# First expert products of the second layer as three fp32r products of split operands, with new orders of work

**Profile.** The page is one execution under the profiler, slowest core; times in us unless marked ns, Lnnn a source line. Parts: engine busy times, 40 slices in busy tenths (PEclk is TensorE's granted clock), DMA queues, the critical chain, the costliest instruction groups (busy, mean ns, idle before and its releaser), DMA issues.

```text
span 155.1 us, 4150 instructions; the slowest of 8 cores (150.3 to 155.1 us)
## 1 busy us (share of the span) xinstructions
PE 146.4 (94%) x1316; PEld 98.7 (64%) x1316; DVE 113.8 (73%) x326; ACT 94.4 (61%) x225; POOL 61.8 (40%) x116
## 2 busy tenths in 40 slices
PE   6969899999999999999999999999999999999881
PEld 3546678667666566657876776666856565765551
DVE  4568499998989896823989957888889685830633
ACT  1332646435867457986853236877868874876940
POOL 7650014799962330330595631034753401040070
PEclk9995999999999999999999659999999999999999
DMA  7880059940970000000440000082000000000001
GB/s 151 205 276 40 11 55 123 263 104 0 292 254 8 0 2 4 0 2 22 129 125 0 4 0 0 5 190 82 4 2 0 4 2 0 0 4 0 4 0 68
DMA packets 6435, 9.45 MB, mean 61 GB/s; under 512 B 744, under 2 KB 5512, under 8 KB 6160
## 3 DMA queue, kind: packets, MB, share of 16 engines
q1 hardware_dynamic: 6192, 9.01, 23.3%
q10 hardware_dynamic: 224, 0.18, 0.4%
HBM read 8.90 MB, written 0.29 MB: 59 GB/s over the span
## 4 chain that ended last, share of the span: by engine, by line
PE 78%; DVE 6%; DMA 5%; ACT 5%; issue 2%; SPq 1%; ACTq 0%; DVEq 0%
PE bank L926 15%; PE bank L891 11%; PE bank L908 10%; PE bank L985 10%; PE bank L976 9%; PE bank L968 6%; DMA in_gatev_s<-in_gatev 5%; ACT probs L1058 2%; PE bank L866 2%; PE bank L899 2%; PE bank L838 2%; PE bank L935 2%; PE bank L828 2%; PE bank L847 2%; PE bank L878 1%
## 5 line engine op out<-in xcount | busy, mean ns | idle before, releaser
L1058 ACT ACTIVATE probs<-bank 128x512 f32<-128x512 f32 (+1 forms) x112 | 55.9, 572 | 19.6 <-PE bank L908 17.9
L891 PE MATMUL bank<-k_rows,q_rows 32*128 32x256 f32 (+3 forms) x160 | 30.6, 374 | 0.5 <-DVE piece_max L1258 0.2
L926 PE MATMUL bank<-probs,v_ext 128*32 128x256 f32 (+1 forms) x448 | 27.2, 369 | 0.5 <-ACT probs L1058 0.4
L1269 DVE TENSOR_REDUCE row_max<-bank 128x1 f32<-128x512 f32 x32 | 20.5, 684 | 5.4 <-PE bank L891 5.2
L1258 DVE TENSOR_REDUCE piece_max<-bank 128x2 f32<-128x512 f32 x32 | 20.4, 684 | 4.5 <-PE bank L891 4.5
L908 PE MATMUL bank<-q_maxed,k_rows 32*128 32x256 f32 (+1 forms) x224 | 23.6, 318 | 0.0
L908 PEld LDWEIGHTS bank<-q_maxed,k_rows 32*128 32x128 f32 x224 | 15.9, 187 | 10.7 <-issue 8.9
L891 PEld LDWEIGHTS bank<-k_rows,q_rows 32*128 32x128 f32 x160 | 17.0, 186 | 6.1 <-issue 4.5
L1266 DVE CUSTOM_DVE_ANT_0 bank<-bank,in_second_s 128x512 f32<-128x512 f32 (+1 forms) x32 | 19.4, 645 | 1.1 <-PE bank L891 1.1
L926 PEld LDWEIGHTS bank<-probs,v_ext 128*32 128x32 f32 x448 | 12.1, 109 | 11.0 <-issue 2.0
L976 PE MATMUL bank<-xnT,in_w_s 128*128 128x256 f32 x64 | 18.4, 394 | 0.0
(11 more groups left out here) (157 smaller groups left out, 255.2 us busy)
## 6 DMA issues: line engine op xcount, KB each, us to landing
spread<-expert_rows SPq DMA_DIRECT2D x32, 128.0 KB, 6.5
in_w_s<-in_w SPq DMA_DIRECT2D x2, 1024.0 KB, 8.6
in_second_s<-in_second SPq DMA_DIRECT2D x1, 645.5 KB, 10.0
in_rope_s<-in_rope SPq DMA_DIRECT2D x1, 512.0 KB, 6.4
in_expert_s<-in_expert SPq DMA_DIRECT2D x1, 512.0 KB, 10.8
in_qk_s<-in_qk SPq DMA_DIRECT2D x1, 256.0 KB, 3.0
in_pick_s<-in_pick SPq DMA_DIRECT2D x1, 256.0 KB, 6.7
out<-x_in SPq DMA_DIRECT2D x2, 128.0 KB, 1.7
```

The costliest lines, as they stand in the source:

```text
L891: mm = pe.matmul(bank[:, c:c + keys.stop - keys.start], q_rows[l][rows, g, P * qb:P * qb + P], k_rows[l][rows, g, keys], start=not over_ma ...
L926: mm = pe.matmul(bank[ROWS * m:ROWS * m + ROWS, HCOLS - n:HCOLS], v_ext[l][:, kb, MEMBERS * g + m, :], probs_of(l, g, t)[:, i, m, c:c + n] ...
L1058: nc.scalar.activation(probs_of(l, g, t)[:, i, m, 0:n], W.bank(step)[:, 0:n], ACT.Exp, scale=1.0 / SQRT_DK)\
L1269: ins = dve.tensor_reduce(most, scores, AX.X, ALU.max)
```

**Timings so far.**

| | before |
|---|---|
| measured, median of 3 | 155.7 us (155.35 to 155.95) |
| the profiled execution's own time | 156.9 us |
| its span, slowest core (core 5) | 155.1 us, mean granted clock 0.967 |
| spans of the other cores | 150.3 to 153.3 us, clock 0.978 to 1.000 |
| TensorE busy | 146.4 us (94%) |
| VectorE busy | 113.8 us (73%) |
| ScalarE busy | 94.4 us (61%) |
| GpSimd busy | 61.8 us (40%) |

**Computes.**

```python
x = L0_attn_x                                   # (8, 512, 128)
xn = _layernorm(x, axis=-1)
s = _L0_attn_ref(xn, ...)                       # 16 heads of 8, RoPE, causal
g = _silu(_L0_ffn_ref(xn, gate_w, expert_w))    # top-1 of 8 experts
x = x + s * g
xn = _layernorm(x, axis=-1)
s = _L1_attn_ref(xn, ..., slopes)               # 16 heads of 8, ALiBi, not causal
g = _silu(_L1_ffn_ref(xn, Wg, W1, W2))
x = x + s * g

def _L1_ffn_ref(x, Wg, W1, W2):                 # 8 experts, top 2, F = 256
    ...
    h = jax.nn.relu(jnp.einsum('nd,edf->enf', xt, W1))   # the products that change
    y = jnp.einsum('enf,efd->end', h, W2)
    out = jnp.einsum('ne,end->nd', combine, y)
```

**Change tried.** The w1 matrix (128 x 2048) is split on the chip, in four pieces of 512 columns: ScalarE rounds a piece to fp32r into `w1_hi`, GpSimd writes the rest into `w1_lo`. These lie in the first layer's `q_rows` and `k_rows`. The transposed tokens of each half are split in the same way, by ScalarE and VectorE from PSUM, into two groups of the first layer's `q_maxed`; the PSUM bank of the transpose is now freed by VectorE's subtraction. Each `h` then consists of three fp32r products that add up in one bank: high x high, high x low, low x high (`TERMS`), in place of one fp32 product. All numbers of `RANK` are new, so the orders of all engines are new; their table is cut here.

```diff
--- before.py
+++ after.py
@@ -38,6 +38,7 @@
 HALF = NBLK // 2
 HCOLS = SEQ // 2
 HID, OSB = 14, 4
+PIECES = 4
 PROBS = 2
 
 
@@ -145,20 +146,21 @@
 FILL_PAUSE, MOST_FILL = 0.008, 0.6
 SLACK = {PE: 0.11, ACT_E: 0.0, DVE: 0.0, POOL: 0.083, SP: 0.0}
 RANK = {
...
-    "st": (-97979.88, -50831.52), "pv": (-286622.0, 18041.93), "oc": (4833.18, -127.26), "oT": (-106844.79, 32416.43),
...
+    "xh": -35349.36, "wh": 1681.26, "k": (-619117.7, -772036.18), "mT": (-468017.87, 684.04), "layer": -164025.78,
...
 }
 
 
@@ -194,6 +196,9 @@
             add(("ln", l, t), r - 2, [f"x{t}"] if l == 0 else [(("res", 0, t), DVE)], (DVE, 0.95), (POOL, 0.72))
             add(("xn", l, t), r - 1, [(("ln", l, t), POOL)], (DVE, 0.6))
             add(("xnT", l, t), r, [(("xn", l, t), DVE)], (PE, 0.22), (ACT_E, 0.373))
+            if l == 1:
+                add(("xh", l, t), r + RANK["xh"], [(("xnT", l, t), ACT_E)], (ACT_E, 0.375), (DVE, 0.42))
+                freed["xnT", l, t] = ("xh", l, t), DVE
         for t in HALVES:
             piece = RANK["piece"] * t if l else RANK["later"] * t
             turned = [(("xnT", l, t), ACT_E)] + (["second"] if l else [])
@@ -242,10 +247,13 @@
                 freed["Y", l, t] = ("silu", l, t), DVE
             else:
                 chunk = lambda n: (n // (E * NF), n // NF % E, n % NF)
+                for n in range(PIECES if t == 0 else 0):
+                    add(("wh", l, n), RANK["wh"] + n, ["w1", (("y0", 0, 1, E - 1), PE)], (ACT_E, 0.6), (POOL, 1.3))
                 for n in range(E * NF):
                     at = E * NF * t + n
                     step, r = ("h", l, *chunk(at)), b + piece + RANK["h"][0] + RANK["h"][1] * n
-                    add(step, r, [(("xnT", l, t), ACT_E), "w1"] + ([(("h", l, *chunk(at - 1)), PE)] if n else []), (PE, 0.43))
+                    add(step, r, [(("xh", l, t), DVE), (("wh", l, n * PIECES // (E * NF)), POOL)] + ([(("h", l, *chunk(at - 1)), PE)] if n else []),
+                        (PE, 0.33))
                     add(step, r + RANK["hid"], [(step, PE)] + ([(("y1", l, *chunk(at - HID)), PE)] if at >= HID else []), (ACT_E, 0.385))
                     gated_by = ("hg", l, *chunk(at))
                     add(gated_by, r + RANK["hg"], [(step, ACT_E), (("bc", l, t, n // NF), QUEUE)], (POOL, 0.73))
@@ -386,7 +394,9 @@
 def activity(step):
 
     kind, l = step[:2]
-    if kind in ("proj", "near", "y0", "h", "y1", "v", "wo"):
+    if kind == "h":
+        return len(TERMS) * HCOLS * COLUMN
+    if kind in ("proj", "near", "y0", "y1", "v", "wo"):
         return 4 * HCOLS * COLUMN
     if kind in ("xnT", "mT", "oT", "onT", "gT", "cm"):
         return HCOLS * COLUMN
@@ -698,6 +708,8 @@
         row_max = sb("row_max", [P, GROUPS, NBLK, MEMBERS])
         piece_max = sb("piece_max", [P, GROUPS, len(HALVES), HALF, MEMBERS])
         chunk_max = sb("chunk_max", [P, GROUPS, CHUNKS, MEMBERS])
+        w1_hi, w1_lo = (tile[0][:].rearrange("p g q -> p (g q)") for tile in (q_rows, k_rows))
+        x_hi, x_lo = (q_maxed[0][:, g] for g in range(2))
         max_part = sb("max_part", [P, GROUPS, NBLK, MEMBERS, ROWS], F32R)
         probs = [sb(f"probs{i}", [P, 2, MEMBERS, SEQ]) for i in range(PROBS)]
         rope_a, rope_b = ({n: sb(f"rope_{part}_{n}", [P, SEQ]) for n in "qk"} for part in "ab")
@@ -745,6 +757,8 @@
         spread_in = {(l, t, e): ctx.enter_context(nc.semaphore(f"spread_in{l}_{t}_{e}")) for l in LAYERS for t in HALVES for e in range(E)}
         ones_set = sig(POOL, "ones_set", ("ones",))
         hid_gated = sig(POOL, "hid_gated", ("hg",))
+        w1_rounded, w1_split = sig(ACT_E, "w1_rounded", ("wh",)), sig(POOL, "w1_split", ("wh",))
+        x_copied, x_rounded = sig(ACT_E, "x_copied", ("xnT", 1)), sig(ACT_E, "x_rounded", ("xh",))
         xe_done, y0_step, y1_step = sig(POOL, "xe_done", ("xe",)), sig(PE, "y0_step", ("y0",)), sig(PE, "y1_step", ("y1",))
         chunks_joined = sig(DVE, "chunks_joined", ("mc",))
         max_hi_done, max_lo_done = sig(POOL, "max_hi_done", ("mx",)), sig(POOL, "max_lo_done", ("mx",))
@@ -829,7 +843,7 @@
                 elif kind == "proj":
                     n, t = step[2:]
                     pe.wait_ge(loaded["second" if l else "qk"], 16)
-                    pe.wait_ge(*W.emptied(("xnT", l, t)))
+                    pe.wait_ge(*(x_copied.at(("xnT", 1, t)) if l else W.emptied(("xnT", 0, t))))
                     old = projected_before(n, t) if l == 0 else None
                     if old:
                         pe.wait_ge(*W.emptied(("proj", 0, *old)))
@@ -970,10 +984,13 @@
                 elif kind == "h":
                     t, e, f = step[2:]
                     c = slice(F * e + P * f, F * e + P * f + P)
-                    pe.wait_ge(loaded["w1"], 16)
+                    pe.wait_ge(*w1_split.at(("wh", 1, (e * NF + f) * PIECES // (E * NF))))
                     pe.wait_ge(*W.emptied(("xnT", 1, t)))
                     W.take(pe, step)
-                    pe.matmul(bank[:, 0:HCOLS], col["w1"][:, c], xnT[1][:, cols_of(t)], start=True, stop=True).then_inc(full, 1)
+                    w, tokens = {"hi": w1_hi, "lo": w1_lo}, {"hi": x_hi, "lo": x_lo}
+                    for n, (a, b) in enumerate(TERMS):
+                        mm = pe.matmul(bank[:, 0:HCOLS], w[a][:, c], tokens[b][:, cols_of(t)], start=n == 0, stop=n == len(TERMS) - 1)
+                    mm.then_inc(full, 1)
                 elif kind == "y1":
                     t, e, f = step[2:]
                     first, last = e == 0 and f == 0, e == E - 1 and f == NF - 1
@@ -997,10 +1014,19 @@
                 kind, l = step[0], step[1]
                 if kind == "xnT":
                     act.wait_ge(*W.filled(step))
-                    nc.scalar.copy(xnT[l][:, cols_of(step[2])], W.bank(step)[:, 0:HCOLS]).then_inc(W.free_sem(step), 1)
+                    nc.scalar.copy(xnT[l][:, cols_of(step[2])], W.bank(step)[:, 0:HCOLS]).then_inc(x_copied.sem if l else W.free_sem(step), 1)
                     if step == steps_of(ACT_E, ("xnT", 0))[-1]:
                         act.wait_ge(loaded["pick"], 16)
                         nc.scalar.copy(pick[:].rearrange("p a n -> p (a n)"), packed["pick"][:]).then_inc(consts, 1)
+                elif kind == "xh":
+                    t = step[2]
+                    act.wait_ge(*W.filled(("xnT", 1, t)))
+                    nc.scalar.copy(x_hi[:, cols_of(t)], W.bank(("xnT", 1, t))[:, 0:HCOLS]).then_inc(x_rounded.sem, 1)
+                elif kind == "wh":
+                    act.wait_ge(loaded["w1"], 16)
+                    act.wait_ge(*y0_step.at(last_of(PE, [("y0", 0, half, E - 1) for half in HALVES])))
+                    c = slice(E * F // PIECES * step[2], E * F // PIECES * (step[2] + 1))
+                    nc.scalar.copy(w1_hi[:, c], packed["w1"][:, c]).then_inc(w1_rounded.sem, 1)
                 elif kind == "hi":
                     n, t = step[2:]
                     c = cols_of(t)
@@ -1193,6 +1219,13 @@
                     dve.wait_ge(*slope_step.at(step, 4))
                     dve.scalar_tensor_tensor(out=slope_col[:], in0=slope_both[:], scalar=col["lo_row"], in1=slope_hi[:].bitcast(F32),
                                              op0=ALU.mult, op1=ALU.add).then_inc(slope_step.sem, 1)
+                elif kind == "xh":
+                    t = step[2]
+                    c = cols_of(t)
+                    dve.wait_ge(*x_copied.at(("xnT", 1, t)))
+                    dve.wait_ge(*x_rounded.at(step))
+                    dve.tensor_tensor(x_lo[:, c], W.bank(("xnT", 1, t))[:, 0:HCOLS], x_hi[:, c].bitcast(F32), ALU.subtract)\
+                       .then_inc(W.free_sem(("xnT", 1, t)), 1)
                 elif kind == "proj" and l == 0:
                     n, turned, c = step[2][0], len(step[2]) == 2, cols_of(step[3])
                     dve.wait_ge(loaded["rope"], 16)
@@ -1378,6 +1411,10 @@
                     pool.wait_ge(*W.emptied(("xnT", l, t)))
                     pool.wait_ge(spread_in[l, t, e], 16)
                     nc.gpsimd.tensor_tensor(spread[e][:, c], xnT[l][:, c], spread[e][:, c], ALU.mult).then_inc(xe_done.sem, 1)
+                elif kind == "wh":
+                    c = slice(E * F // PIECES * step[2], E * F // PIECES * (step[2] + 1))
+                    pool.wait_ge(*w1_rounded.at(step))
+                    nc.gpsimd.tensor_tensor(w1_lo[:, c], packed["w1"][:, c], w1_hi[:, c].bitcast(F32), ALU.subtract).then_inc(w1_split.sem, 1)
                 elif kind == "hg":
                     t, e, f = step[2:]
                     c = cols_of(t)
```

More of the change, by code:

```diff
@@ L147 @@
 RANK = {
[6 rows of a table removed]
[L154 to L157, removed]
@@ L158 @@
-    "at_pv": (-99682.04, -686752.89, 19413.71, 99873.73, -25633.43, 18232.96, 211300.72, 134094.99, 80600.79, -15348.18, 19178.56, 3482.37, -22807.89, 102629.34, -152060.84, -41334.26),
```

(12 more changed lines are left out.)

**Predicted.** TensorE was taken to bound the kernel, with 78% of the chain of waits. 155.7 us less 2.2 to 3.2 us for cheaper products, nothing for the new orders, gave about 153; predicted 153.2 us, range 150.3 to 157.3 us.

**Outcome.** Run time went up by 3.7%.

The changed kernel takes 162.4 us (median of 4 runs, 160.96 to 167.28) against 155.8 us before in the same runs. The ratio is 1.037, 95% interval 1.030 to 1.043: slower by some 3.7%, outside the range given. In some executions one core or a few meet a slow stretch of their own at a lower clock and lift the time; the medians are over all executions, while the ratios leave out those where it is marked, so that the medians don't divide out to them exactly.

A forecast was written before the change was run, and what follows sets the result against it.

The forecast's parts named there:

- What a product costs: Second layer's first expert products: one fp32 product costs about 0.43 us, three fp32r products of 256 columns take 0.36 us.
- hopeful bound: Second layer's first expert products: three fp32r products estimated at 0.33 us in long runs, which would save 3.2 us.
- The rival feared in the prediction: On 128 rows each fp32r product costs 0.20 us, 0.60 us a trio, adding 5.4 us: 161 us; chance of slower 0.21.
- What that saves: Second layer's 32 first expert products: 32 x 0.07 = 2.2 us saved, or 3.2 us at the long-run estimate.
- The new orders: They shift work around the hole at 84 to 94 us, where the clock stood at 0.66; counted as nothing.
- The added splitting "lies elsewhere": Splitting runs on ScalarE, VectorE and GpSimd; GpSimd's 5.2 us set against 2.45 of 8 us busy between 62 and 70 us.
- When the split weights come: First layer's rows die near 66.4 us, first split weights at about 68.5 us, shortly before most of these products run.

**Why the prediction was wrong.**

It said 153.2 us and faster; the kernel became slower, 162.4 us against 155.8, ratio 1.037. Point by point:

- **What a product costs: right, but for its hopeful bound.** The prediction put three fp32r products of 256 columns at 0.36 us against 0.43 us for one fp32 product, from the starts of a small selection trio on 32 rows. The changed kernel's chain of waits shows two such products, six records, in 0.71 and 0.76 us:

```profile
98.87 0.71 PE bank L992 x6
...
102.46 0.76 PE bank L992 x6
```

  The rival feared in the prediction, 0.60 us for a trio on 128 rows, did not come. Nor did its 0.33 us for long runs, from which the larger saving of 3.2 us came: no run's chain shows less than 0.35 us. Of the six such pairs on the chain four took 0.71 or 0.76 us, the other two 0.95 and 1.06 us.
- **What that saves: too large.** It took 32 x 0.07 = 2.2 us to 3.2 us off the end. From the start of the second half's normalisation in the second layer to the end, where most of these products lie, the same orders (the slope operations moved, see the next point) took 77.4 us with fp32 products and 76.9 us with split ones: 0.5 us. With the orders of the kernel before, it was 76.5 and 75.8 us: 0.7 us. In the first pair 24 of the 32 products lie there, which at 0.07 us would be 1.7 us. TensorE's busy time fell by only 1.0 us (72.7 to 71.7), and it stood idle for 0.6 us longer (5.2 against 4.6), waiting for the other engines.
- **The new orders: the step that failed.** The prediction counted nothing for them, though they replace every priority; it looked for their effect only at 84 to 94 us, at a slow stretch of the slowest core in which five of the eight cores had the full clock. They are the main cause: with the new orders alone, single fp32 products and no splitting, the kernel took 161.3 us, and the median core 156.4 us against 151.2 us. They put the five small slope operations, which only the second layer needs, ahead of an addition that TensorE has nothing left to do without, and beside five products of GpSimd in a row. (The kernel before had them ahead of an earlier addition of the same kind, where two were held up and TensorE had other work.) Four of the five took about 0.6 us in place of 0.16 to 0.22 us, TensorE stood for 1.61 us at 31 us, and then the granted clock was 0.50 from 33 to 39 us. All eight cores have this slow stretch (0.66 or 0.83 over 30 to 40 us); none had it before. With that one step moved to a later place, where GpSimd falls idle, and nothing else changed, the kernel took 157.8 us, ratio 1.019 in place of 1.037, the clock stayed at 1.00 there in all eight cores, and the median core's span fell from 158.6 to 154.6 us: 4.0 of the 7.4 us that it had lost (151.2 before).
- **The added splitting "lies elsewhere": wrong.** It looked at GpSimd's busy time, 2.45 of 8 us, found room for 5.2 us, and stopped there. But while GpSimd subtracts for w1, VectorE's gate operations, which read SBUF alone, are held up. The two gate operations took 1.16 and 1.37 us; with GpSimd's subtractions left out they took 0.29 and 0.43 us, and the turn between the layers (from the sum ahead of the gate to the second half's normalisation) was 1.8 us shorter. In four of the eight cores the clock fell behind this wait as well (0.83 from 70 to 80 us), which made their turn some 1.3 us longer still. The page SBUF — State Buffer of the Trainium skill, section "SBUF: two separate sides", says that VectorE and GpSimd share one pair of ports as an exclusive lock for the whole instruction, and names VectorE's 2-port modes and its operations with two SBUF inputs; both traces agree: an operation of 0.16 us became one of 0.64 us beside GpSimd operations of 0.7 us, and one of 0.43 us became 1.37 us beside those of 1.3 us. In the kernel before the gate operations ran at 60 us, where there was slack (17.2 us from the sum to the normalisation, against 8.3 us in the new orders without the subtractions); the new orders have them at 73 us, where the residual, the normalisation and TensorE all wait for them.
- **When the split weights come: too early, and wrong in what it means.** The prediction had the first piece at about 68.5 us. In the changed kernel it was there at 74.5 us in the slowest core and from 71.5 us in the others, since the new orders also put the first layer's last expert products, for which the splitting waits, 14 us later. In the old orders 68.3 us came true, but "shortly before most of these products run" left out that TensorE takes its list in order. With the split products in the old orders it stood 2.75 us before the first of them, its mean clock from 70 to 80 us was 0.57 to 0.92 in the eight cores, and that kernel took 160.8 us. So splitting into rows that die so late forces other orders; with the old ones, as placed here, it lost as much; that no other placement would do is not shown.

The loss in a median core of 7.4 us is then made up of 4.0 us for the place of the slope operations, 1.8 us for the splitting less its gain (154.6 against 152.8 us with and without it, slopes moved), and 1.6 us that the orders cost otherwise (152.8 against 151.2 us). These are spans of one profiled execution each; the medians over all executions (158.5, 154.5, 153.2 and 151.2 us) give 4.0, 1.3 and 2.0 us. The last two are smaller than the intervals of the timed runs (1.019 and 1.020 with and without the splitting). Of the 1.6 us, 0.9 us lie behind the second half's normalisation (77.4 against 76.5 us), where the new orders leave 24 of the 32 expert products in place of 20, and TensorE is busy for 72.7 us in place of 71.0. What the rest is stays open.

**What to carry to other kernels.**

A change that comes with a new order is first of all a new order: compare the two lists around every critical wait before counting what the operations save, and look for small steps that nobody needs yet in front of one that TensorE waits for, for what GpSimd does beside them, and for what TensorE has left to do meanwhile. Room in an engine's busy time isn't room on the ports: beside GpSimd products, count VectorE's operations on SBUF at the length of GpSimd's. And a hole of one or two microseconds costs more than itself when the clock falls behind it, so a scheduler that fills holes by estimated durations must have the contended ones.

**What the hardware showed beyond that.**

- A VectorE addition that reads a PSUM bank and one SBUF tile kept its 0.42 us beside GpSimd products. It stands in the kernel before (core 7) with GpSimd busy from 27.47 us for 2.79 us:

```profile
27.47 2.79 POOL L1380 TENSOR_TENSOR spread<-xnT,spread 128x256 f32<-128x256 f32 x4
...
29.34 0.42 DVE L1283 TENSOR_TENSOR q_maxed<-bank,q_rows 128x256 fp32r<-128x256 f32 x1
```

- A very small operation is held up too: four columns (0.16 us alone) took 0.64 us beside GpSimd products of 0.7 us, four times as long.
- The window from 30 to 40 us of the changed kernel, with the hole of 1.6 us in it, and the window from 70 to 80 us of the split products in the old orders, behind a hole of 2.75 us, have the same mean clock of 0.66, with TensorE busy for 84% and 93% of them (core 3 and core 1): much of what such a hole costs comes after it.
